# Graph attention with expert layer: edge groups of 32 destinations with five gathers of 128 rows

**Profile.** The page is one execution under the profiler, slowest core; times in us unless marked ns, Lnnn a source line. Parts: engine busy times, 40 slices in busy tenths (PEclk is TensorE's granted clock), DMA queues, the critical chain, the costliest instruction groups (busy, mean ns, idle before and its releaser), DMA issues.

```text
span 1551.5 us, 22030 instructions
## 1 busy us (share of the span) xinstructions
PE 1282.0 (83%) x6462; PEld 987.1 (64%) x6463; DVE 867.6 (56%) x2601; ACT 725.5 (47%) x1834; POOL 764.1 (49%) x710
## 2 busy tenths in 40 slices
PE   0657799989899989758888879874699999999990
PEld 0546455546555655346677758752699999999980
DVE  6769788888799767524565746657511111111115
ACT  0357666656567666524454635532034344344330
POOL 3300778877778883047777777740422222222220
PEclk9979899999999999969999989986799999999995
DMA  7011733733643471234655554532022222121117
GB/s 224 5 39 60 196 106 98 195 99 97 163 124 105 129 223 43 97 97 116 176 166 135 176 167 130 162 86 78 11 95 95 92 94 95 36 92 37 37 32 250
DMA packets 124734, 172.93 MB, mean 111 GB/s; under 512 B 54466, under 2 KB 94457, under 8 KB 124654
## 3 DMA queue, kind: packets, MB, share of 16 engines
q0 software_dynamic: 32544, 88.53, 21.0%
q1 hardware_dynamic: 86800, 78.89, 16.3%
q10 hardware_dynamic: 5310, 4.58, 0.9%
HBM read 137.30 MB, written 34.64 MB: 111 GB/s over the span
## 4 chain that ended last, share of the span: by engine, by line
PE 57%; DVE 18%; DMA 8%; POOL 5%; issue 5%; ACT 4%; SPq 1%; ACTq 0%; DVEq 0%; POOLq 0%
PE bank L1370 13%; PE bank L1378 12%; PE bank L1252 11%; PE bank L1203 10%; PE bank L1324 5%; POOL arena L754 5%; DMA arena<-rows,idx_e 4%; DVE ring_a L1790 3%; DVE ohk L1512 2%; PE bank L1117 2%; PE bank L1139 1%; DMA arena<-ytab 1%; PE bank L1235 1%; DVE st L1446 1%; DVE ohs L1509 1%
## 5 line engine op out<-in xcount | busy, mean ns | idle before, releaser
L754 POOL DMA_INDIRECT arena<-rows,idx_e x462 | 501.8, 1086 | 205.8 <-issue 103.0
L1252 PE MATMUL bank<-ring_a,slots 128*65 128x384 f32 (+1 forms) x1000 | 344.8, 459 | 42.6 <-DVE ring_a L1790 38.2
L979 ACT ACTIVATE ring_a<-vbb,slots 128x384 f32<-128x384 f32 (+1 forms) x500 | 243.8, 562 | 15.0 <-DMA vbb<-v_rows 11.7
L1252 PEld LDWEIGHTS bank<-ring_a,slots 128*65 128x65 f32 x1000 | 139.3, 144 | 168.4 <-issue 99.5
L1324 PE MATMUL bank<-h2t,ring_a 128*128 128x257 f32 x650 | 181.3, 414 | 64.1 <-DVE ring_a L1866 64.0
L1203 PE MATMUL bank<-arena,ring_a 128*128 128x257 f32 (+1 forms) x924 | 222.7, 392 | 0.0
L1203 PEld LDWEIGHTS bank<-arena,ring_a 128*128 128x128 f32 x924 | 182.5, 198 | 37.2 <-issue 5.4
L1790 DVE SCALAR_TENSOR_TENSOR ring_a<-ring_a,arena 128x1536 f32<-128x1536 f32 (+1 forms) x125 | 192.3, 1539 | 19.6 <-ACT ring_a L979 14.2
L1082 ACT ACTIVATE ring_a<-bank,cols 128x128 f32<-128x128 f32 x432 | 128.3, 370 | 156.6 <-PE bank L1370 156.4
L1324 PEld LDWEIGHTS bank<-h2t,ring_a 128*128 128x128 f32 x650 | 123.2, 201 | 97.0 <-DVE ring_a L1866 81.6
L1866 DVE SCALAR_TENSOR_TENSOR ring_a<-ring_a,p,arena 128x256 f32<-128x256 f32 (+1 forms) x175 | 79.8, 464 | 139.5 <-ACT ring_a L1058 135.2
(11 more groups left out here) (276 smaller groups left out, 1721.0 us busy)
## 6 DMA issues: line engine op xcount, KB each, us to landing
counts_all<-arena SPq DMA_DIRECT2D x13, 800.0 KB, 10.1
arena<-counts_all SPq DMA_DIRECT2D x13, 800.0 KB, 6.3
arena<-in_L_ffn_W SPq DMA_DIRECT2D x8, 1024.0 KB, 7.5
arena<-rows,idx_e POOLq DMA_INDIRECT x462, 2.9
arena<-ytab SPq DMA_DIRECT2D x4, 1280.0 KB, 10.9
XB<-general_sums SPq DMA_DIRECT2D x38, 130.0 KB, 3.1
vbb<-in_L_ffn_W SPq DMA_DIRECT2D x4, 1024.0 KB, 5.2
spare<-in_L_ffn_W SPq DMA_DIRECT2D x4, 1024.0 KB, 7.7
```

Source lines behind the costliest of these rows:

```text
L754: pool.indirect_dma_start(to[:, k, 0:width], None, table, bass.IndirectOffsetOnAxis(idx_e[:, m * PAIR + k:m * PAIR + k + 1], 0)).then_inc( ...
L979: ins = act.activation(S1[q % SLOTS1][:, h * k * P:(h + 1) * k * P].rearrange("p (t n) -> p t n", n=P), vb1[:, 0:k, h, :], ACT.Copy, scale ...
L1252: pe.matmul(bank[h][0:CH + 1, 0:w_], slots[:, s, h * (CH + 1):(h + 1) * (CH + 1)], S1[q % SLOTS1][:, h * w_:(h + 1) * w_], start=(s == 0), ...
```

**Starting point.**

| what | before |
|---|---|
| time, median of 3 runs | 1557.42 us (1556.2 to 1560.1) |
| time of the profiled execution | 1553.43 us |
| its span, first to last instruction | 1551.5 us |
| TensorE matmul busy | 1282.0 us (83%) |
| VectorE busy | 867.6 us (56%) |
| GpSimd busy | 764.1 us (49%) |
| ScalarE busy | 725.5 us (47%) |
| mean granted TensorE clock | 0.928 of full speed |

**Computes.**

```python
def _gat(x, src, dst, W, a_src, a_dst, b, heads, ch, concat):
    h = (x @ W).reshape(n, heads, ch)
    es = (h * a_src).sum(-1)
    ed = (h * a_dst).sum(-1)
    e = jax.nn.leaky_relu(es[src] + ed[dst], SLOPE)
    m = jax.ops.segment_max(e, dst, num_segments=n)
    w = jnp.exp(e - m[dst])
    den = jax.ops.segment_sum(w, dst, num_segments=n)
    alpha = w / den[dst]
    msg = h[src] * alpha[:, :, None]
    out = jax.ops.segment_sum(msg, dst, num_segments=n)
...
h = _gat(x, src, dst, W1, a1_src, a1_dst, b1, HEADS, HID, True)     # 4 heads of 64
h = jax.nn.relu(_layernorm(h, ln_g, ln_b))
out = _gat(h, src, dst, W2, a2_src, a2_dst, b2, 1, D_OUT, False)    # 1 head of 256
...
x = x + gnn(layernorm(x));  x = x + ffn(layernorm(x))               # top 2 of 8 experts
```

**Change tried.** A group of edges now has 32 destinations in one piece (PW) and five visits of 128 rows, which may hold edges to any of the 32, where it had two windows of 16 with three visits each. The weights of a visit are written for all 32 destinations. The runs of packed edges are fetched in two lots of their own shapes: 104 windows with 12 runs each for the dense tiles, 46 groups with 20 runs each for the edge tiles; the second gives row indices and destinations without the separate computation. GpSimd clears the second layer's weight columns and gathers its first four groups before it waits for the flags. Some loads of general sums are put three steps earlier.

```diff
-PAIR = 2 * VISITS
+PAIR = 5
+PW = 2 * WIN
 PAIRS = (NW - DW) // 2
 EDGE_TILES = range(ND, NT)
+
+GROUP_N, GROUP_V = (DW, PAIRS), (VISITS, PAIR)
+GROUP_R = tuple(n * P // RUN for n in GROUP_V)
...
-W2_AT, W_STEP = 3072, VISITS * P + WIN
+W2_AT = 3328
...
-                for k in range(RUNS):
-                    pool.indirect_dma_start(Gk[0:GW, g, k * RUN:(k + 1) * RUN], None, runs,
-                                            bass.IndirectOffsetOnAxis(rows_i[0:GW, g, k:k + 1], 0)).then_inc(s_rg[g], 16)
+            for g in range(2):
+                for k in range(GROUP_R[g]):
+                    pool.indirect_dma_start(Gk[g][0:GROUP_N[g], k * RUN:(k + 1) * RUN], None, runs,
+                                            bass.IndirectOffsetOnAxis(rows_i[0:GROUP_N[g], g, k:k + 1], 0)).then_inc(s_rg[g], 16)
...
-            pool.wait_ge(s_ix, 1)
+            pool.wait_ge(s_lk, 2)
             for n in range(PAIRS):
                 gather_rows(n, rows1, T1W)
+            pool.wait_ge(s_mm, Q1 * HEADS)
+            pool.wait_ge(s_pv, PAIRS * PAIR)
+            pool.memset(ring_a[:, W2_AT:W2_AT + P // PW * W_PAIR], 0.0).then_inc(s_wz, 1)
+            pool.wait_ge(s_ht, 16 * NT)
+            for n in range(PAIRS, PAIRS + ROW_SLOTS[1]):
+                gather_rows(n, rows2, T2W)
             pool.wait_ge(s_fl, 2)
             wide2 = pool.value_load(flags[0:1, 1:2], min_val=0, max_val=1)
             with pool.If(wide2 > 0):
                 general_layer(1, 1)
             pool.wait_ge(s_gen, 2)
-            pool.wait_ge(s_mm, Q1 * HEADS)
-            pool.wait_ge(s_pv, PAIRS * PAIR)
-            pool.memset(ring_a[:, W2_AT:W2_AT + PER_TILE * VISITS * P], 0.0).then_inc(s_wz, 1)
-            pool.wait_ge(s_ht, 16 * NT)
-            for n in range(PAIRS, 2 * PAIRS):
+            for n in range(PAIRS + ROW_SLOTS[1], 2 * PAIRS):
...
-                for g, i, t in tiles_at(G1, norm_of, q, -3):
+                for g, i, t in tiles_at(G1, norm_of, q, -6):
...
+                if g == 0:
+                    act.activation(lo_s[:, :, :], a, ACT.Copy)
+                    act.activation(kk_s[:, :, :].rearrange("p v w -> p w v"), b, ACT.Copy).then_inc(s_lk, 1)
+                else:
+                    act.activation(idx_e[:, :].rearrange("p (w v) -> p w v", v=PAIR), a, ACT.Copy)
+                    act.activation(dst_e[:, :].rearrange("p (w v) -> p w v", v=PAIR), b, ACT.Copy).then_inc(s_lk, 1)
...
-                for k, f in zip(KEY_BANKS[g], (f_lo, f_kk)):
-                    for v in range(VISITS):
-                        ins = pe.transpose(bank[k][:, v * GW:(v + 1) * GW], f[0:GW, v * P:(v + 1) * P], ident[0:GW, 0:GW])
+                n = GROUP_N[g]
+                for k, f in zip(KEY_BANKS[g], ((f_lo, f_kk), (f_src, f_pdl))[g]):
+                    for v in range(GROUP_V[g]):
+                        ins = pe.transpose(bank[k][:, v * n:(v + 1) * n], f[0:n, v * P:(v + 1) * P], ident[0:n, 0:n])
...
-                pair(PAIRS + p, W2T, lambda m: W2[2 * k + m // VISITS][:, m % VISITS, :], bank[4 + t % 2], k == 0, p == last_pair(t))
+                pair(PAIRS + p, W2T, lambda m: W2[k][:, m, :], bank[4 + t % 2], k == 0, p == last_pair(t))
...
+            def unpack_pairs():
+
+                v.wait_ge(s_rg[1], 16 * GROUP_R[1])
+                v.wait_ge(s_ut, 1)
+                r = slice(0, GROUP_N[1])
+                e = Gk[1][r]
+                v.tensor_scalar(u_src[r], e, 0xFFF, None, ALU.bitwise_and)
+                link(v.tensor_scalar(u_dst[r], e, 12, None, ALU.logical_shift_right))
+                v.tensor_copy(f_src[r], u_src[r])
+                link(v.tensor_scalar(f_pdl[r], u_dst[r], wb_p[r, 1:2], None, ALU.subtract))
...
-            def row_indices():
-
-                v.wait_ge(s_lk, 2)
-                n = PAIRS * PAIR
-
-                def by_window(a):
-                    return a.rearrange("p (w v) -> p w v", v=VISITS)
-                kk = kk_s[:, :, DW:NW].rearrange("p v w -> p w v")
-                hi = spare[:, 0:n].bitcast(i32)
-                hf = spare[:, n:2 * n]
-                link(v.tensor_scalar(by_window(hi), kk, -1.0, None, ALU.add))
-                link(v.tensor_scalar(hi, hi, 4, None, ALU.arith_shift_right))
-                link(v.tensor_scalar(hf, hi, 0.0, None, ALU.max))
-                v.scalar_tensor_tensor(by_window(dst_e[:, :]), by_window(hf), -float(WIN), kk, ALU.mult, ALU.add)
-                link(v.scalar_tensor_tensor(by_window(idx_e[:, :]), by_window(hf), float(P), lo_s[:, DW:NW, :], ALU.mult, ALU.add))
-                v.sem_inc(s_ix, 1)
-
             def hits(n, copies):
 
-                p, m = n % PAIRS, copies * WIN
+                p, m = n % PAIRS, copies * PW
                 after(v, s_pw, n)
                 o = hit[:, 0:PAIR * m]
                 v.tensor_tensor(o.rearrange("p (e k d) -> p e k d", e=PAIR, k=copies),
-                                iota_w[:, 1:1 + WIN].unsqueeze(1).unsqueeze(1).broadcast_to([P, PAIR, copies, WIN]),
-                                dst_e[:, p * PAIR:(p + 1) * PAIR].unsqueeze(2).unsqueeze(2).broadcast_to([P, PAIR, copies, WIN]), ALU.is_equal)
-                return o.rearrange("p (q v m) -> p q v m", q=2, v=VISITS)
+                                iota_w[:, 1:1 + PW].unsqueeze(1).unsqueeze(1).broadcast_to([P, PAIR, copies, PW]),
+                                dst_e[:, p * PAIR:(p + 1) * PAIR].unsqueeze(2).unsqueeze(2).broadcast_to([P, PAIR, copies, PW]), ALU.is_equal)
+                return o.rearrange("p (e m) -> p e m", e=PAIR)
 
             def pair_weights1(p):
-                t, k = ND + p // (PER_TILE // 2), p % (PER_TILE // 2)
+                t, k = ND + p // (P // PW), p % (P // PW)
                 if p == 0:
                     v.wait_ge(s_wz, 1)
+                    v.wait_ge(s_lk, 2)
+                o = hits(p, HEADS)
                 g, s_in, there = slot_of(p)
                 v.wait_ge(s_in, there)
                 v.wait_ge(s_ve[t % 2], 16 * ((t - ND) // 2 + 1))
                 after(v, s_pv, (p - 1) * PAIR)
-                o = hits(p, HEADS)
-                w, m = W1x[p % 2], HEADS * WIN
-                link(v.tensor_tensor(w,
-                                     g[:, :, W1T:T1W].rearrange("p (q v) h -> p q v h", q=2).unsqueeze(4).broadcast_to([P, 2, VISITS, HEADS, WIN]),
-                                     ve1[t % 2][:, 2 * k * m:2 * (k + 1) * m].rearrange("p (q h d) -> p q h d", q=2, h=HEADS)
-                                     .unsqueeze(2).broadcast_to([P, 2, VISITS, HEADS, WIN]), ALU.mult))
-                for q in range(2):
-                    ins = v.scalar_tensor_tensor(w[:, q], w[:, q], 1.0, o[:, q].rearrange("p v (h d) -> p v h d", h=HEADS), ALU.max, ALU.mult)
-                ins.then_inc(s_pw, 1)
+                w, m = W1[p % 2], HEADS * PW
+                link(v.tensor_tensor(w.rearrange("p e (h d) -> p e h d", h=HEADS),
+                                     g[:, :, W1T:T1W].unsqueeze(3).broadcast_to([P, PAIR, HEADS, PW]),
+                                     ve1[t % 2][:, k * m:(k + 1) * m].rearrange("p (h d) -> p h d", h=HEADS).unsqueeze(1).broadcast_to([P, PAIR, HEADS, PW]),
+                                     ALU.mult))
+                v.scalar_tensor_tensor(w, w, 1.0, o, ALU.max, ALU.mult).then_inc(s_pw, 1)
 
             def pair_weights2(p):
                 n = PAIRS + p
-                t, k = ND + p // (PER_TILE // 2), p % (PER_TILE // 2)
+                t, k = ND + p // (P // PW), p % (P // PW)
                 if p == 0:
                     v.wait_ge(s_wz, 2)
+                o = hits(n, 1)
                 if k == 0 and (t - ND) % 4 == 0:
-                    v.wait_ge(s_vbs, 3 + (t - ND) // 4)
+                    v.wait_ge(s_vbs, B1[0][1] + 2 + (t - ND) // 4)
                 _, s_in, there = slot_of(n)
                 v.wait_ge(s_in, there)
                 v.wait_ge(s_pe, p + 1)
-                after(v, s_pv, (n - PER_TILE // 2 + 1) * PAIR if p >= PER_TILE // 2 else 0)
-                o = hits(n, 1)
-                w = W2x[k]
+                after(v, s_pv, (n - P // PW + 1) * PAIR if p >= P // PW else 0)
+                w = W2[k][:, :, k * PW:(k + 1) * PW]
 
                 def of_edge(a):
-                    return a.rearrange("p (q v) -> p q v", q=2).unsqueeze(3).broadcast_to([P, 2, VISITS, WIN])
-                c = (t - ND) * P + 2 * k * WIN
-                rows = ve2[:, c:c + 2 * WIN].rearrange("p (q d) -> p q d", q=2).unsqueeze(2).broadcast_to([P, 2, VISITS, WIN])
-                link(v.tensor_tensor(w, of_edge(pe2[:, n % 2, 1, :]), rows, ALU.mult))
+                    return a.unsqueeze(2).broadcast_to([P, PAIR, PW])
+                c = (t - ND) * P + k * PW
+                link(v.tensor_tensor(w, of_edge(pe2[:, n % 2, 1, :]), ve2[:, c:c + PW].unsqueeze(1).broadcast_to([P, PAIR, PW]), ALU.mult))
                 link(v.tensor_tensor(w, w, of_edge(pe2[:, n % 2, 0, :]), ALU.max))
```

(120 more changed lines are left out.)

16 lines of the change are left out of this document (7 added, 9 removed).

**After the run.** Run time went down by 3.7%.

| what | before | after |
|---|---|---|
| time, median | 1557.99 us (8 runs, 1553.7 to 1560.4) | 1498.5 us (8 runs, 1496.4 to 1503.7) |
| ratio, 95% interval | | 0.9626 [0.9609, 0.9644] |
| time of the profiled execution | 1553.43 us | 1508.1 us |
| its span | 1551.5 us | 1506.2 us |
| TensorE matmul busy | 1282.0 us | 1244.9 us (83%) |

The kernel became 59.5 us faster. The profiled execution after is a long one of its kind: 9.6 us above the median, at a mean granted TensorE clock of 0.927 where the eight executions of the median show 0.933 to 0.938.

A forecast was written before the change was run, and what follows sets the result against it. It took GpSimd's gathers to pace the second layer, with TensorE nearly level, and TensorE and VectorE to fill the first. 48 + 10 + 7 = 65 us less gave 1,492 us, range 1,462 to 1,522 us.

The forecast's parts named there:

- Second layer, 48 us: Second attention layer: GpSimd's gathers set the pace, TensorE nearly level at 254 us against 260; 48 us less.
- the 59 us of the gathers: Second attention layer: 230 gathers instead of 276 take 292 us instead of 351, 59 us less of GpSimd.
- First layer, 10 us: First attention layer: TensorE loses 21 us of visits, VectorE's wider pair operations cancel most of it; 10 us less.
- The term for the width: First attention layer: VectorE's pair operations at 640 wide instead of 384 add about 0.8 us a pair, 37 us over the layer.
- Between the layers, 7 us: Between the layers: memset and first 20 gathers no longer wait for flags, general sums' loads asked for earlier; 7 us less.
- The way to slower: Both layers: VectorE's full 37 us delays the first, freed visits give nothing, second keeps its pace; about 1,590 us, slower 0.04.

**Why the prediction was right.**

The main cause of the 59.5 us is the number of gathers in the second attention layer. GpSimd issued one every 1.27 us nearly back to back, and this layer waited for them; with 46 fewer of them, and gathers that begin earlier, it went from 380.3 to 332.5 us. What shows it is a kernel with the sixth gather put back as a gather that nothing reads, and nothing else: it took 1546.1 us instead of 1498.5, and the layer 376.8 us, 44.3 more. Whether GpSimd's own instruction or the transfer behind it sets the gathers' pace is open.

Point by point, against the forecast of 65 us less and 1,492 us:

- *Second layer, 48 us, gathers first and TensorE close behind.* Right in mechanism. Putting the gather back costs 47.6 us. Putting the sixth visit back instead raised TensorE's busy time in the layer from 289.9 to 302.5 us and cost 10.5 to 12.6 us of the kernel's time. So TensorE was nearly level, as forecast, which fits that less than the 59 us of the gathers was had. The stage's 48 us hold about 6 us that come from the earlier start of the gathers: without the moves between the layers it lasts 338.5 us. That the stage met the forecast's 48 us to the microsecond is in part luck: the fewer gathers and visits gave 42, and the forecast counted the start apart.
- *First layer, 10 us, since VectorE's wider pair work takes back most of what TensorE gives.* Right in mechanism; the profiles give about 3 to 6 us. With VectorE's three operations at 384 wide again the kernel took 1479.3 us, 19.2 us less, and the layer 521.0 us, where it took 539.3 to 546.1 with the wide ones and 544.6 and 547.6 before the change. TensorE gave 14 to 18 us of busy time (496.9 before, 478.9 to 483.2 after), where 21 were forecast. The term for the width has a slip: 0.9, 0.9 and 1.0 us a group, against 1.81 before, are 1.0 us more and 46 us over the layer, not the 0.8 and 37 that were carried on. By busy time it was 33.4 us. A part of an operation doesn't grow with its width: 552 ns at 384 and 817 ns at 640 are 1.035 ns an element and 154 ns besides. A comparison of keys that the change doesn't touch took 6.6 us more on top, for a reason that is open, so VectorE's total rose by 36.6 us; that this is the forecast's 37 is luck.
- *What the forecast left out in the first layer.* It put nothing on the gathers there. Yet in 360 us of it GpSimd was 281 us in gathers and 51 us in their issue, and VectorE waited 14.3 us in front of its hits, nearly all of it for them; after the change that wait is gone, and GpSimd waits for TensorE instead. With the narrow operations the layer was 24 to 27 us shorter than before the change, more than TensorE's busy time fell (496.9 to 477.0 us), so a part of the gain may come from there, or from the hits that are now computed ahead of that wait. No run separates the two.
- *Between the layers, 7 us.* With both moves undone the kernel was 7.8 us slower by its medians, 9.5 by its ratios. The place was partly another: the pause shrank by about 4 us, and some 6 us show inside the second layer, whose gathers are further ahead when its dense steps begin.
- *The way to slower, VectorE's extra work in full and the old pace in the second layer.* It didn't come: about half of that work shows in the time, the first layer got no longer, and the second layer kept its pace a gather, with fewer gathers.

The terms from the runs are 42 us (second layer, without the early start), 8 to 10 us (the moves, with the 1.6 us by which they lengthen the stretch ahead of the experts) and 3 to 6 us (first layer): 53 to 58 of 59.5 us. The rest is within what the executions of one kernel differ by, and is given to no stage.

**What to carry to other kernels.**

Count the instructions of the engine that issues the transfers, not only the bytes: where gathers ran back to back here, one in six fewer shortened the stage by an eighth (48 of 380 us, about 6 of them from an earlier start), and then the engine next in line was level. When a group is made wider so that it needs fewer gathers and visits, price the masked elementwise work that grows with the width on the other engine; here it took back most of what the layer with four heads could have gained (521.0 us with narrow operations, 539.3 to 546.1 with wide ones, 544.6 and 547.6 before). In the layer with one head the same widening added 0.26 us of VectorE a group instead of 0.73. Test an engine's part by adding work to it that nothing needs: a gather, or a visit with weights of zero. And price the added work by the engine's total busy time, not by its own records: 46 added visits, whose records sum to 27.6 us, raised TensorE's busy time by 15 to 19 us.

**What the runs showed of the hardware.**

A gather of 128 rows took 0.95 us of GpSimd and 0.30 us to the next in the second layer (983 ns mean after the change), but 1,263 ns into the arena and 1,342 ns into the other buffer in the first, in single cases 3.5 us. The Trainium skill, GPSIMD Engine Reference, section Key points, says that GpSimd shares its SBUF interfaces with VectorE and contends with instructions of two SBUF inputs. The first layer's longest VectorE operation, 1.75 us with two inputs of 1,536 elements, is such an instruction, and the trace agrees with it in the order of time: the 118 gathers of the first layer that overlap one of them took 1,522 ns in the mean, the other 112 took 1,074. Of the 64 gathers longer than 1.5 us, 56 ended 0.78 to 0.85 us after one of these operations did. No run here took the operation away, so this is argued and not shown.

In the first layer a microsecond of VectorE's work was worth 0.45 to 0.52 us of time and one of TensorE's 0.5 to 0.6 us. In a stage where two engines are busy 329 and 325 of 360 us, each one's busy share says little on what a change of it is worth.
